# Adding the last chunk's tiny row sums: from eight matmuls on PE to eight PSUM writes on ScalarE

**Profiler page.** How to read it: one execution, slowest core, us unless ns; L and a number is a source line. 1 busy time by engine, 2 the same in 40 slices (tenths; PEclk the granted TensorE clock), 3 DMA queues, 4 the chain that set the end, 5 groups by cost and what they waited for, 6 DMA issues and landing times.

```text
span 423.0 us, 8454 instructions
## 1 busy us (share of the span) xinstructions
PE 415.9 (98%) x3335; PEld 409.7 (97%) x3335; DVE 374.5 (89%) x404; ACT 309.0 (73%) x306; POOL 24.9 (6%) x44
## 2 busy tenths in 40 slices
PE   8899999999999999999999999999999999999996
PEld 7788899999999999999999999999999999999996
DVE  4887999999999399999995699999992999999955
ACT  4589898999983778867664889769574789586622
POOL 1011100000000400000000400000001200000003
PEclk9999999999999999999999999999999999999999
DMA  8950059555556436548388166747478165567302
GB/s 267 390 208 7 2 201 347 200 201 198 198 200 235 164 143 249 207 126 313 116 294 302 42 205 224 256 140 262 147 264 287 57 243 205 194 222 259 116 3 97
DMA packets 22585, 82.40 MB, mean 195 GB/s; under 512 B 1531, under 2 KB 14113, under 8 KB 14242
## 3 DMA queue, kind: packets, MB, share of 16 engines
q1 hardware_dynamic: 22276, 81.81, 54.8%
q10 hardware_dynamic: 286, 0.27, 0.2%
HBM read 77.86 MB, written 4.21 MB: 194 GB/s over the span
## 4 chain that ended last, share of the span: by engine, by line
PE 96%; DVE 2%; ACT 1%; issue 0%; POOL 0%; DVEq 0%; ACTq 0%; POOLq 0%
PE ps L772 53%; PE ps L774 26%; PE ps L653 5%; PE ps L794 2%; PE ps L795 2%; PE ps L796 2%; PE ps L641 2%; PE ps L595 1%; DVE adj_s L880 1%; DVE h_raw L865 0%; ACT hnT L434 0%; PE ps L621 0%; PE ps L612 0%; ACT xn L424 0%; DVE y L1087 0%
## 5 line engine op out<-in xcount | busy, mean ns | idle before, releaser
L774 PE MATMUL ps<-hp_lo,w_hi 128*128 (+1 forms) x936 | 226.8, 282 | 0.0
L772 PE MATMUL ps<-hp_hi,w_hi 128*128 (+1 forms) x936 | 226.7, 282 | 0.0
L880 DVE SCALAR_TENSOR_TENSOR adj_s<-R,p,adj_s 128x1024 f32<-128x1024 f32 x128 | 165.4, 1334 | 24.0 <-ACT adj_s L450 23.8
L772 PEld LDWEIGHTS ps<-hp_hi,w_hi 128*128 128x128 f32 x936 | 176.8, 189 | 0.0
L774 PEld LDWEIGHTS ps<-hp_lo,w_hi 128*128 128x128 f32 x936 | 176.6, 189 | 0.0
L458 ACT ACTIVATE w_hi<-adj_s 128x2048 fp32r<-128x2048 f32 x64 | 122.3, 1912 | 37.5 <-DVE adj_s L880 37.1
L890 DVE SCALAR_TENSOR_TENSOR w_lo<-adj_s,w_hi 128x2048 fp32r<-128x2048 f32 x64 | 146.2, 2285 | 0.0
L450 ACT ACTIVATE adj_s<-adj_s 128x2048 f32<-128x2048 int32 x64 | 122.3, 1911 | 25.6 <-DMA adj_s<-adj_t 25.3
L772 PE MATMUL ps<-hp_hi,w_lo 128*128 (+1 forms) x944 | 123.0, 283 | 0.0
L772 PEld LDWEIGHTS ps<-hp_hi,w_lo 128*128 128x128 f32 x944 | 117.3, 189 | 0.0
L653 PE MATMUL ps<-W1x,hnT 128*128 128x258 f32 x128 | 30.2, 381 | 0.4 <-ACT hnT L434 0.4
(11 more groups left out here) (110 smaller groups left out, 188.1 us busy)
## 6 DMA issues: line engine op xcount, KB each, us to landing
adj_s<-adj_t SPq DMA_DIRECT2D x64, 1024.0 KB, 4.9
x_s<-x SPq DMA_DIRECT2D x7, 512.0 KB, 8.5
o_s<-x SPq DMA_DIRECT2D x3, 1024.0 KB, 8.1
out<-o_s SPq DMA_DIRECT2D x6, 512.0 KB, 6.9
R<-r_rows SPq DMA_DIRECT2D x1, 1536.0 KB, 6.4
adj_s<-x SPq DMA_DIRECT2D x1, 1024.0 KB, 5.5
out<-adj_s SPq DMA_DIRECT2D x8, 128.0 KB, 1.7
x_s<-x SPq DMA_DIRECT2D x2, 256.0 KB, 3.9
```

What stands on the lines that cost most here:

```text
L772: last = pe.matmul(acc, block_w, hh, start=fresh, stop=False)
L774: pe.matmul(acc, block_w, hl, start=False, stop=False)
L880: last = dve.scalar_tensor_tensor(sgn, R[:, ds(ic * CW, CW)], p[:, ds(source(r, c) + s, 1)], sgn, ALU.max, ALU.mult)
```

**Timings so far.**

| what | value |
| --- | --- |
| time, median of 3 | 424.49 us (424.48 to 424.57) |
| profiled execution's own time | 424.74 us |
| its span in the profile | 423.0 us |
| PE busy (share of the span) | 415.9 us (98%) |
| DVE busy | 374.5 us (89%) |
| ACT busy | 309.0 us (73%) |
| POOL busy | 24.9 us (6%) |
| chain that ended last | PE 96%, DVE 2%, ACT 1% |
| granted PE clock | full in all 40 slices |

**Computes.**

```python
h = maximum(layernorm(x), 0) @ W1 + b1
e = leaky_relu((h @ a1)[:, None] + (h @ a2)[None, :] + b2, 0.2)
attention = softmax(where(adj > 0, e, -1e12), axis=1)   # adj is 4096 x 4096 int32
out = x + elu(attention @ h)
```

**Modification.** The matmuls for the tiny sums go, and so do the operand of ones and the two-part rounding of the sums. ACT writes the scaled sums into each bank in full precision right behind its copy of chunk three out of that bank. PE's first matmul of chunk four into a bank waits for this write and accumulates onto it, where it started a new sum before. The scaling itself (one DVE instruction) stays. `skip_group_check` only tells the build not to ask for a starting matmul.

```diff
--- before.py
+++ after.py
@@ -146,8 +146,6 @@
         hs = sb("hs", [P, KC, GROUPS])
         hsum = sb("hsum", [P, KC])
         h_sum = sb("h_sum", [P, HW])
-        h_tiny = sb("h_tiny", [P, HW], fp32r)
-        ones64 = sb("ones64", [P, P], fp32r)
         gm = sb("gm", [P, 8])
         p = sb("p", [P, TILES])
         u = sb("u", [P, TILES])
@@ -216,7 +214,7 @@
         cr_end = sem("cr_end")
         hsum_kept = sem("hsum_kept")
         ones_col = sem("ones_col")
-        tiny_ready = sem("tiny_ready")
+        seeded = sem("seeded")
         prep_done = sem("prep_done")
         eps_ready = sem("eps_ready")
         h_sum_set = sem("h_sum_set")
@@ -331,7 +329,6 @@
             pool.wait_ge(pool_c, 2)
             pool.affine_select(out=ident[:, :], in_=ident[:, :], compare_op=ALU.not_equal, fill=1.0, base=0,
                                pattern=[[-1, P]], channel_multiplier=1).then_inc(pool_c, 1)
-            pool.memset(ones64[:, :].bitcast(fp32), 1.0 / 64).then_inc(h_sum_set, 1)
             pool.memset(h_sum[:, F:F + 1], float(N)).then_inc(h_sum_set, 1)
             pool.memset(h_sum[:, F + 1:HW], 0.0).then_inc(h_sum_set, 1)
             pool.memset(b1x[:, F:HW], 0.0).then_inc(b1_zero, 1)
@@ -523,7 +520,15 @@
                 act.wait_ge(hp_whole, pair_no(0, r, c))
                 act.activation(hp_hi[:, pair, :], h_raw[:, pair, :], ACT.Copy).then_inc(hp_pair, 1)
 
-            def evacuate(ic):
+            def seed(ib):
+
+                act.wait_ge(evacuated, (CHUNKS - 2) * BANKS + ib + 1)
+                act.activation(ps[:, ib, 0:HW], h_sum[:, :], ACT.Copy).then_inc(seeded, 1)
+
+            def evacuate(ic, seeds=False):
+
+                if seeds:
+                    act.wait_ge(prep_done, 1)
                 act.wait_ge(summed, 2 * ic + 1)
                 for ib in range(BANKS):
                     if ib < BANKS - 1:
@@ -531,6 +536,8 @@
                     else:
                         act.wait_ge(pe_done, ic * PAIRS + PAIRS)
                     act.activation(y[:, ib, :], ps[:, ib, 0:HW], ACT.Copy).then_inc(evacuated, 1)
+                    if seeds:
+                        seed(ib)
 
             def exp_y(ic, hf, js):
 
@@ -554,7 +561,7 @@
                     if not (begin and c == 0):
                         high(ic, r, c)
                     if r is FIRST_ROUND and c == 0 and not first:
-                        evacuate(ic - 1)
+                        evacuate(ic - 1, seeds=last)
                     if begin and c == 1:
                         exp_r()
                     if not (last and r is LAST_ROUND and c >= SLOTS - 2) and not (begin and c == 0):
@@ -724,10 +731,6 @@
             pe.matmul(ps[:, GB, 0:P], ones[:, :], diag[:, :], start=True, stop=True).then_inc(g_ps, 1)
             project(7, 1)
 
-            def add_tiny(ib):
-
-                pe.matmul(ps[:, ib, 0:HW], ones64[:, :], h_tiny[:, :], start=False, stop=False)
-
             def first_tile():
 
                 pe.wait_ge(hi_ready, 1)
@@ -747,7 +750,7 @@
                 for ib in range(BANKS):
                     pe.matmul(ps[:, ib, 0:HW], w_hi[:, 0, 0, ib * P:(ib + 1) * P], hp_lo[:, 0, :], start=False, stop=False)
 
-            def pair(ic, m, b, first, begin=False):
+            def pair(ic, m, b, first, begin=False, last_chunk=False):
 
                 n = ic * PAIRS + m
                 for part, w in ((0, w_hi), (1, w_lo)):
@@ -767,11 +770,14 @@
                             acc = ps[:, ib, 0:HW].unsqueeze(1)
                             block_w = w[:, b, s, ib * P:(ib + 1) * P]
                             fresh = begin and part == 0 and s == 0
-                            if fresh:
+                            if fresh and last_chunk:
+                                pe.wait_ge(seeded, ib + 1)
+                            elif fresh:
                                 pe.wait_ge(evacuated, (ic - 1) * BANKS + ib + 1)
-                            last = pe.matmul(acc, block_w, hh, start=fresh, stop=False)
+                            last = pe.matmul(acc, block_w, hh, start=fresh and not last_chunk, stop=False,
+                                             skip_group_check=last_chunk)
                             if part == 0:
-                                pe.matmul(acc, block_w, hl, start=False, stop=False)
+                                pe.matmul(acc, block_w, hl, start=False, stop=False, skip_group_check=last_chunk)
                 last.then_inc(pe_done, 1)
 
             def last_pairs(ic, m, b, first, n, last_chunk):
@@ -779,33 +785,29 @@
                 pe.wait_ge(lo_ready, ic * PAIRS + m + n)
                 if first:
                     pe.wait_ge(hp_ready, m + n - 1)
-                if last_chunk:
-                    pe.wait_ge(prep_done, 1)
                 for ib in range(BANKS):
                     acc = ps[:, ib, 0:HW].unsqueeze(1)
                     col = slice(ib * P, (ib + 1) * P)
-                    if last_chunk:
-                        add_tiny(ib)
                     for k in range(n):
                         for s in range(2):
                             hh = hp_hi[:, ds(2 * (m + k) + s, 1), :]
                             hl = hp_lo[:, ds(2 * (m + k) + s, 1), :]
                             end = k == n - 1 and s == 1
-                            pe.matmul(acc, w_hi[:, b + k, s, col], hh, start=False, stop=False)
-                            pe.matmul(acc, w_hi[:, b + k, s, col], hl, start=False, stop=False)
-                            last = pe.matmul(acc, w_lo[:, b + k, s, col], hh, start=False, stop=end)
+                            pe.matmul(acc, w_hi[:, b + k, s, col], hh, start=False, stop=False, skip_group_check=last_chunk)
+                            pe.matmul(acc, w_hi[:, b + k, s, col], hl, start=False, stop=False, skip_group_check=last_chunk)
+                            last = pe.matmul(acc, w_lo[:, b + k, s, col], hh, start=False, stop=end, skip_group_check=last_chunk)
                     if ib < BANKS - 1:
                         last.then_inc(bank_done, 1)
                 last.then_inc(pe_done, n)
 
             def chunk(ic, first=False, last=False, tail=1):
                 for b in range(SLOTS):
-                    pair(ic, b, b, first, begin=b == 0)
+                    pair(ic, b, b, first, begin=b == 0, last_chunk=last)
                 with pe.Fori(1, ROUNDS - 1) as r:
                     for b in range(SLOTS):
-                        pair(ic, r * SLOTS + b, b, first)
+                        pair(ic, r * SLOTS + b, b, first, last_chunk=last)
                 for b in range(SLOTS - tail):
-                    pair(ic, PAIRS - SLOTS + b, b, first)
+                    pair(ic, PAIRS - SLOTS + b, b, first, last_chunk=last)
                 last_pairs(ic, PAIRS - tail, SLOTS - tail, first, tail, last)
 
             chunk(0, first=True)
@@ -987,14 +989,9 @@
 
             def tiny():
 
-                dve.wait_ge(h_sum_set, 3)
+                dve.wait_ge(h_sum_set, 2)
                 dve.wait_ge(hsum_kept, 1)
-                dve.tensor_scalar(h_sum[:, :], h_sum[:, :], TINY, None, ALU.mult).then_inc(tiny_ready, 1)
-                rest = slice(P // 2, P)
-                dve.wait_ge(tiny_ready, 1)
-                dve.tensor_copy(h_tiny[:, :], h_sum[:, :]).then_inc(tiny_ready, 1)
-                dve.wait_ge(tiny_ready, 2)
-                dve.tensor_tensor(h_tiny[rest, :], h_sum[rest, :], h_tiny[rest, :].bitcast(fp32), ALU.subtract).then_inc(prep_done, 1)
+                dve.tensor_scalar(h_sum[:, :], h_sum[:, :], TINY, None, ALU.mult).then_inc(prep_done, 1)
 
             def invert_y(ic):
                 dve.wait_ge(y_whole, ic + 1)
```

**Estimate beforehand.** The prediction took PE to bound the kernel from the first main-loop pairs on. Seven matmuls fewer at the end gave 424.49 - 0.84 = 423.65 us, with nothing added for the other changes; range 423.35 to 424.25 us.

**Effect.** The edit hardly moved the run time (-0.13%).

| | before | changed |
| --- | --- | --- |
| median | 424.56 us (424.33 to 424.93, 22 runs) | 424.04 us (423.75 to 424.31, 22 runs) |
| ratio | | 0.9987, interval 0.9981 to 0.9993 |
| profiled execution, its span | 424.74 us, 423.0 us | 423.92 us, 422.1 us |
| PE busy | 415.9 us | 415.0 us |
| DVE busy | 374.5 us | 373.3 us |

The kernel is 0.52 us faster by the medians (0.12%; the interval of the ratio allows 0.3 to 0.8 us). The executions of each kernel fall into two groups: before, 17 took 424.33 to 424.71 us and 5 took 424.84 to 424.93 us; changed, 11 took 423.75 to 423.97 us and 11 took 424.10 to 424.31 us. The busy times of the page move in the direction that the diff says: PE loses 0.9 us, ACT gains 2.6 us. Where it matters has to be read from the two passages that the change touches.

A forecast was written before the change was run, and what follows sets the result against it.

The forecast's parts named there:

- fewer matmuls at the end: End of the kernel: eight matmuls go, PE ends 0.97 us sooner, and the kernel's end moves by 0.84 us.
- Seven count, not eight: Last reciprocal: DVE comes to it from banks 5 and 6, so only seven matmuls of 0.121 us count, 0.84 us.
- DVE is held until then anyway and ends unchanged: Chunk three to four: masks start at 328.65, but POOL's addition until 330.74 holds DVE, so their end stays.
- They just fit: Chunk three to four: ACT's copy and seed take 0.70 us per bank, where a bank leaves 0.72 us.
- the shorter DVE preparation in chunk one: Chunk one: DVE's preparation gets 0.7 us shorter, which meets no PE wait.

**Why the prediction was right, and where it missed.**

The forecast was 423.65 us, in a range of 423.35 to 424.25, with faster by over 0.2% and no change nearly even. The kernel took 424.04 us, 0.52 us less than before (ratio 0.9987, interval 0.9981 to 0.9993). It lies in the range; the gain was to be 0.84 us. The range is 0.9 us wide and would have held any gain from 0.24 to 1.14 us over the 424.49 us it started from, so the time alone says little of the mechanism. The lengths of the stages do.

**Main cause: fewer matmuls at the end, confirmed.** PE bounds the last two pairs, and eight matmuls of 0.12 us left them. The time from the last 16 low matmuls ahead of them to DVE's last operation fell from 15.87 to 15.06 us, by 0.81 us. With the matmuls removed and no ACT write put in, it was 15.07 us: the whole gain comes from this removal. The forecast for this term was 0.84 us.

**Seven count, not eight: nearly so.** The prediction said that the work on bank 6 holds DVE anyway, so that bank 7's matmul is worth nothing. With the matmuls of banks 0 to 6 removed the end took 15.09 us; with only bank 7's removed, 15.82 us against 15.87. The first seven bring 0.78 us and the eighth 0.03 to 0.05. The two paths, through bank 6's work and through bank 7's last matmul, stood only 0.05 us apart. That is also why seven matmuls of 0.121 us brought 0.78 us and not 0.84 us: PE had held the last reciprocal by 0.05 us. A reciprocal with no wait listed before it did not mean that PE was out of it.

**The failed step: "DVE is held until then anyway and ends unchanged".** The prediction let ACT's next conversion of the adjacency, and with it the start of DVE's masks, slip by 0.4 us; counted from chunk four's first matmul the masks start 0.61 us later. It said rightly that this slip is hidden: DVE's masks cannot finish while POOL adds to chunk three's copy, and in all seven traces with the whole addition they end 2.27 to 2.29 us after it ends, however late they start. But it took POOL's start as fixed. POOL waits for the copy of bank 7, and this copy now stands behind seven writes. Relative to chunk four's first matmul it starts at 0.38 us (326.04 - 325.66), where it was 0.20 us (326.01 - 325.81). POOL's addition, the end of the masks and the low part follow, each 0.15 to 0.17 us later, and before the change the low part was done only 0.15 us ahead of its use. PE now waits about 0.07 us for it and is 0.13 and 0.17 us behind by the next pair in two executions; why the loss grows over those 16 matmuls is not shown. Chunk four takes 78.76 and 78.81 us in these two, 78.63 us before: the give-back is 0.13 to 0.18 us. Two runs pin it down. Without the writes chunk four took 78.62 us. With the writes kept and POOL's addition cut to two columns it took 78.61 us, and the masks took 2.48 us instead of 4.33. So it is the chain from the late copy through POOL to DVE that costs, not a wait of PE for the writes themselves.

**"They just fit" was nearly right.** A copy and a write were put at 0.70 us; they take 0.73 us, against the 0.71 us in which PE finishes a bank. The term that was too small is the step from a write to the next copy, put at 0.28 us and measured at 0.33 us. So ACT falls behind PE from bank to bank, by 0.18 us at bank 7's copy. PE still waits for no write: bank 7's is done 0.5 us before PE comes to it. With each write done twice a bank took 1.15 us, PE waited 0.64 us at each of three banks, and the kernel took 426.61 us.

**The sum.** 0.81 us less 0.13 to 0.18 us is 0.63 to 0.68 us, and the medians show 0.52 us. The executions say where the rest went. Those of each kernel fall into two groups some 0.3 to 0.4 us apart. The means of the shorter groups are 424.52 and 423.90 us, those of the longer groups 424.90 and 424.23 us: the change gains 0.62 us in one and 0.67 us in the other, as the stages say. The medians fall short of this because 5 of 22 executions before and 11 of 22 after are in the longer group. In the same way the kernel with the matmuls removed and no writes has nearly the changed kernel's median (424.01 against 424.05 us), but is 0.16 and 0.14 us faster group by group, which is the give-back. The groups were seen only after the runs. They look like two lengths of the start-up phase: the trace of the changed kernel at 423.92 us has 8.55 us there, the one at 424.29 us has 8.86 us. Two traces do not prove it, and why the shares differ stays open.

**Off the path, as said:** the shorter DVE preparation in chunk one (0.7 us of work) met no wait of PE. From PE's first normalised rows to chunk four it takes 317.02 us before and 317.11 us in the changed kernel, and 317.09 us where only the matmuls were removed and the preparation stayed.

**What to carry to other kernels.**

When work is put behind a step of another engine, look at who waits for the last of those steps, not only for the first user of the new result. A chain that hides a delay behind a third engine hides it only if that engine's own start does not move: write down what releases it. Where two paths arrive 0.05 us apart, taking away the longer one is worth only the distance to the next, and a path that holds an operation by so little may show no wait before it, as at the last reciprocal here. And before two medians are compared to a few tenths of a microsecond, look at the single executions: where they fall into groups, compare group with group.

**What the runs showed of the hardware.**

POOL's addition over 2064 elements stops DVE's masks, which read two SBUF tensors each: two of them took 4.78 us beside it before, 4.33 us in the changed kernel, where 2.05 us of overlap were left (328.70 to 330.75), and 2.48 us without it. The Trainium skill, page "GPSIMD Engine Reference", section "1. Specifications", says that GpSimd and VectorE share their SBUF interfaces and contend when a VectorE instruction has two SBUF inputs. By that rule, the trace agrees, and here the sharing comes near a full stop: 4.33 - 2.48 = 1.85 us lost in those 2.05 us.

A write of 258 fp32 columns into PSUM by ACT takes 0.39 us, as long as a copy out of it (0.37 to 0.39 us). One that waits for ACT's own semaphore starts 0.40 to 0.42 us after the instruction ahead of it started; one that waits for nothing new starts 0.32 to 0.33 us after a write, and ACT's next conversion started 0.28 us after a copy (326.01 to 326.29 before).

PE's work before the first normalised rows takes a different time in each execution: PE reaches those rows between 8.31 and 8.86 us in eight traces, and chunk four then begins 317.02 to 317.11 us later in every one. Part of it is the first 18 matmuls on the ones tile, which took 3.71 to 4.21 us with a granted clock of 1.00 in each of these stretches. But 4.21 us there went with 8.50 us as well as with 8.86, so a good part of it lies behind them, and no row read here explains it. A spread of 0.55 us ahead of the main loop is as large as the effect of the change. The length of chunk four, where PE had no wait in it, repeated to 0.03 us (78.60 to 78.63 us in five traces), and that of the end with all eight matmuls gone to 0.01 us (15.06 to 15.07 us in five).
